# Last dilation regrouped: four taps summed on GpSimd, two taps added singly, the third S plane accumulated at ten pieces, twelve constant matmuls

## The chip, the cores and the metric

The kernel runs on one core of a Trainium2 chip. Times are device microseconds of the whole execution. The kernel before takes 332.55 us (median of 3 runs, 331.61 to 334.92). In the profile, PE is TensorE's matmuls, PEld its weight loads, DVE is VectorE, ACT ScalarE, POOL GpSimd, SP the engine that issues transfers.

## The reference, cut to what matters

Input x has 4 images of 128 channels, 32 by 32. After a normalization over channels, a 1x1 convolution to 32 channels gives xd. Then four branches, one for each dilation d in (1, 4, 8, 12):

```python
f = softmax(conv2d(xd, w_cat, dil=d, pad=d), axis=1)   # 9 filters per pixel
xp = pad(xd, d)
out = 0
for i in range(3):
    for j in range(3):
        out += xp[:, :, i*d:i*d+H, j*d:j*d+W] * f[:, k:k+1]; k += 1
```

The concatenation of xd and the four branches goes through a 1x1 convolution (w_scale2), a group normalization and ReLU, another 1x1 convolution with normalization and ReLU, and is added to x. A mixture of experts over the 4096 tokens (8 experts, the top 2 of each token) follows. The change touches only the four branches and their 1x1 convolution.

## The kernel before, in words

The four images of 32 channels lie side by side on 128 partitions, 1024 pixels along the free side. A dilation has nine taps, and a tap's product is xd, shifted, times the filter of that tap. Its useful area is what the shift leaves of the plane: for dilation 12 the centre has 1024 pixels, an edge tap 640, a corner tap 400. A product over 512 elements is cut into two pieces; there are 68 pieces, 18 in each of the first three dilations (0 to 53), 14 in the fourth (54 to 67).

For each piece g, TensorE copies the filter row to all channels of an image (`spread`, L1287) into one of three PSUM banks; VectorE multiplies (L893). So `spread(g)` waits for product g - 3. The 1x1 convolution is linear, so products may be summed before it. `PLAN` (L321) gives each tap a kind, `TAP` (L322) its number:

- S: the centre, written into the S plane (SUM2). s: written into a ring of three buffers, from which GpSimd adds it into the S plane (L503). VectorE waits before an s product for the add of the third-last one (L882).
- D: written into the D plane (SUM1). E: written into a buffer of its own, and added into the D plane by VectorE itself (L900) right behind its product.
- P: accumulated by TensorE directly from its buffer.

`accumulate` (L1290, matmul on L1303) adds a plane or a P product through the 1x1 weights into PSUM banks 6 and 7, one matmul for each half image. A float32 matmul of this kind leaves two records. `ACCUMULATE` (L363 to L373) gives each its place, as a count of pieces: D at seven pieces behind the start of the E tap, P at three, the S plane 14 pieces behind the start of the dilation's last tap, and 4 for the last dilation. It is sorted by that count, and TensorE issues at step g first `spread(g)`, then what stands at g, then the turning of logits and filters of the next dilation (L1258, L1269). The softmax of the next dilation runs on VectorE between products (L854 to L869), ScalarE copies logits and turned filters (L624, L640). The first piece of a dilation waits for its filters' copy.

After the last accumulation VectorE takes statistics of both banks (L905): the first half waits for all accumulations but the last, the second for all. `keep_busy(n, b)` (L1233) issues n constant fp16 matmuls of 512 columns into bank b, whose results nobody reads; the kernel calls it at several places, not in the loop over pieces.

The piece numbers of the fourth dilation before: 54, 55 centre (S); 56, 57 tap 3 (P); 58, 59 tap 5 (s); 60, 61 tap 7 (P); 62 tap 2 (s); 63, 64 tap 1 (D); 65 tap 6 (s); 66 tap 8 (P); 67 tap 0 (E).

Of the kernel before, what the change touches and what calls it, by code (L numbers as in the profile page):

```python
# [39 lines left out]
ND = len(DILS)  # L40
HALF = HW // 2
RH = HH // 2
PT = HW // P
# [75 lines left out]
def build(nc, x, small, c16, experts, out):  # L119
    ctx = ExitStack()  # L120
    with ctx:
        def sb(name, shape, dt=F32):
            return ctx.enter_context(nc.sbuf_tensor(name, shape, dt))
# [84 lines left out]
        at = sb("at", [P, 4, NJ])  # L208
# [23 lines left out]
        def k16_(name):  # L232
            a, b = C16[name]
            return k16[:, a:b]

        def bank(i, n=512):
            return PS[:, i, 0:n]
# [4 lines left out]
        def plane(v, w=WW):  # L242
            return v.rearrange("p (h w) -> p h w", w=w)

        def reach(d, k, r0=0, r1=HH):

            oy, ox = DILS[d] * (k // 3 - 1), DILS[d] * (k % 3 - 1)
            return max(r0, -oy), min(r1, HH - oy), max(0, -ox), min(WW, WW - ox)

        def seen(t, d, k, part_):  # L250

            oy, ox = DILS[d] * (k // 3 - 1), DILS[d] * (k % 3 - 1)
            a, b, c, e = part_
            return t[:, a + oy:b + oy, c + ox:e + ox]

        def pieces(d, k):

            a, b, c, e = reach(d, k)
            if (b - a) * (e - c) <= HALF:
                return [(a, b, c, e)]  # L260
            mid = (a + b + 1) // 2
            return [(a, mid, c, e), (mid, b, c, e)]
# [55 lines left out]

        PLAN = ('SsDssEsss', 'SsDssEsss', 'SsDssEsss', 'SPsPsDsPE')  # L321
        TAP = 3 * ((4, 3, 1, 5, 7, 0, 2, 6, 8),) + ((4, 3, 5, 7, 2, 1, 6, 8, 0),)  # L322
        LOGIT_TAP = (4, 3, 5, 1, 7, 0, 2, 6, 8)
        CENTRE = KK // 2
        NPR = ND * KK
        PIECES = [(n, part_) for n in range(NPR) for part_ in pieces(n // KK, TAP[n // KK][n % KK])]
        NPIECES = len(PIECES)
        BEGIN = [[m for m, _ in PIECES].index(n) for n in range(NPR)] + [NPIECES]
        assert all(BEGIN[d * KK] == 2 * d * KK for d in range(ND))

        def region(d, k):

            a, b, c, e = reach(d, k)
            return lambda v: plane(v)[:, a:b, c:e]
# [6 lines left out]
        def of_kind(kinds, n):  # L341

            return sum(1 for m in range(n) if PLAN[m // KK][m % KK] in kinds)

# [5 lines left out]
        def product_buffer(n):  # L350
            d, kind = n // KK, PLAN[n // KK][n % KK]
            return {"S": SUM2[:, d % 2, :], "D": SUM1[:, d % 2, :], "E": OWN, "s": RING[:, of_kind("s", n) % 3, :],
                    "P": DIRECT[:, of_kind("P", n) % 2, :]}[kind]
# [3 lines left out]
        TOP = 3  # L357
        SOFTMAX_STEPS = (0, 1, 2, 3, 4, 6)
        FILTERS_AT = 2 * TOP + 8
        LOGITS_AT = (8, 9, 9, 10, 11, 12, 12, 13, 14)  # L360
        FIRST_FILTERS_AFTER = 5

        ACCUMULATE = []  # L363
        for n in range(NPR):
            d, kind = n // KK, PLAN[n // KK][n % KK]
            for h in range(2):
                if kind == "E":
                    ACCUMULATE.append((BEGIN[n] + 7 + h, d, "D", h))
                if kind == "P":
                    ACCUMULATE.append((BEGIN[n] + 3 + h, d, n, h))  # L370
                if n % KK == KK - 1:
                    ACCUMULATE.append((BEGIN[n] + h + (14 if d < ND - 1 else 4), d, "S", h))
        ACCUMULATE.sort(key=lambda a: a[0])  # L373

        def accumulated(d, what):

            return 2 + [a[1:] for a in ACCUMULATE].index((d, what, 1))
# [113 lines left out]
        def _(pool):  # L491
# [3 lines left out]
            for d in range(ND):  # L495
                for n in range(d * KK, (d + 1) * KK):
                    if PLAN[d][n % KK] == "s":
                        pool.wait_ge(prod_done, BEGIN[n + 1])
                        if of_kind("s", n) > of_kind("s", d * KK):
                            pool.wait_ge(ring_used, of_kind("s", n))  # L500
                        k = TAP[d][n % KK]
                        total = region(d, k)(SUM2[:, d % 2, :])
# [280 lines left out]
        def _(dve):  # L783
# [89 lines left out]
            for n in range(NPR):  # L873
                d, k = n // KK, n % KK
                buffer = product_buffer(n)
                kind = PLAN[d][k]
                if kind in "SD" and d >= 2 and kind in PLAN[d - 2]:
                    dve.wait_ge(acc_done, accumulated(d - 2, kind))
# [4 lines left out]
                if kind == "E" and of_kind("E", n):  # L883
                    dve.wait_ge(own_used, of_kind("E", n))
                tap, done = TAP[d][k], 0
                for g in range(BEGIN[n], BEGIN[n + 1]):
# [326 lines left out]
        def _(pe):  # L1213
# [19 lines left out]
            def keep_busy(n, b):  # L1233

                for _ in range(n):
                    nc.tensor.matmul(bank(b), k16_("ident"), k16_("sel")[:, 0:HALF], start=True, stop=True)  # L1236

            def logits(d, tap):

                if tap == 0 and d >= 1:  # L1240
                    pe.wait_ge(log_done, 2 * d)
                k = LOGIT_TAP[tap]
                for h in range(2):
                    part_ = a, b, c, e = reach(d, k, h * RH, (h + 1) * RH)
                    for i, t in enumerate(XP):
                        last = nc.tensor.matmul(plane(PS[i * (P // 2):(i + 1) * (P // 2), h, :])[:, a - h * RH:b - h * RH, c:e],  # L1246
                                                WCB[:, k, d, :],
                                                seen(t, d, k, part_), start=(tap == 0), stop=(tap == KK - 1))
                if tap == KK - 1:
                    last.then_inc(logit_done, 1)  # L1250

            def turn_logits(d, i):

                if i % (PT // 2) == 0:
                    pe.wait_ge(log_done, 2 * d + 1 + (i > 0))
                    if d >= 1:
                        pe.wait_ge(ftc_done, d)
                last = nc.tensor.matmul(PS[:, 5, i * B * KK:(i + 1) * B * KK], LOG[:, d % 2, i * P:(i + 1) * P],  # L1258
                                        prm_("fold"), start=True, stop=True)
                if i == PT - 1:  # L1260
                    last.then_inc(tlog_done, 1)

            def turn_filters(d):

                pe.wait_ge(fhl_done, d + 1)
                w = 2 * B * KK
                for i in range(PT):
                    b = LOWER_FILTERS_BANK if d == 0 and i >= PT // 2 else 5
                    last = nc.tensor.transpose(PS[0:w, b, i * (P // 2):(i + 1) * (P // 2)].bitcast(F16),  # L1269
                                               FHL[:, d, :, :].rearrange("p a b -> p (a b)")[:, i * w:(i + 1) * w],  # L1270
                                               k16_("ident"))
                    if d == 0 and i == PT // 2 - 1:
                        last.then_inc(upper_ft_done, 1)
                last.then_inc(ft_done, 1)

            def spread(g):

                n, (a, b, c, e) = PIECES[g]
                d, k, h = n // KK, n % KK, g - BEGIN[n]
                if k == 0 and d == 0:  # L1280
                    pe.wait_ge(ftc_done if h else upper_ftc_done, 1)
                elif k == 0 and h == 0:
                    pe.wait_ge(ftc_done, d + 1)
                if g >= 3:
                    pe.wait_ge(prod_done, g - 2)
                tap = TAP[d][k]
                nc.tensor.matmul(bank(FB_BANK[g % 3], (b - a) * (e - c)), k16_("sel")[0:8 * KK, tap * P:(tap + 1) * P],  # L1287
                                 plane(FT[0:8 * KK, d, :])[:, a:b, c:e], start=True, stop=True).then_inc(fb_done, 1)

            def accumulate(d, what, h):  # L1290
# [7 lines left out]
                else:  # L1298
                    pe.wait_ge(prod_done, BEGIN[what + 1])
                    k, source = TAP[d][what % KK], product_buffer(what)  # L1300
                a, b, c, e = reach(d, k, h * RH, (h + 1) * RH)
# [26 lines left out]
            for tap in range(KK):  # L1328
                logits(1, tap)
                if tap == FIRST_FILTERS_AFTER:  # L1330
                    turn_filters(0)

            for g in range(ACCUMULATE[-1][0] + 1):
                if g < NPIECES:
                    spread(g)
                for at, d, what, h in ACCUMULATE:
                    if at == g:
                        accumulate(d, what, h)
                d, at = divmod(g, 2 * KK)
                if d + 1 < ND and at < PT:  # L1340
                    turn_logits(d + 1, at)
                if d + 1 < ND and at == FILTERS_AT:
                    turn_filters(d + 1)
                for tap in range(KK):
                    if d + 2 < ND and LOGITS_AT[tap] == at:
                        logits(d + 2, tap)

            keep_busy(12, 5)

# [188 lines left out]
```

## Time and profile before

| | us |
|---|---|
| median of 3 runs | 332.55 |
| profiled execution | 334.31 |
| its span, first to last instruction | 332.5 |
| TensorE busy in the span | 281.2 |
| VectorE, ScalarE, GpSimd busy | 166.0, 148.6, 181.2 |
| mean granted TensorE clock | 0.89 |

The busy times are averages over stages. The stage of the four dilations lasts from about 35 to 95 us of the span; the experts from about 150 to 300 us. The granted clock is given as a share of 2.4 GHz, and 0.50 is the lower level, 1.2 GHz. Only the profiled execution has times of single instructions.

### The profile page before, as it was taken

The numbers are of one execution on the slowest core, as the hardware profiler recorded it, in microseconds if no ns is written. First come the engines' busy times: TensorE is split into PE (matmuls) and PEld (weight loads), VectorE is DVE, ScalarE is ACT, GpSimd is POOL, SyncE is SP. The second block draws the span as 40 slices with busy tenths as digits, with TensorE's granted clock in tenths as the row PEclk, the third lists the DMA queues.
The fourth block names the chain that finished last, engine by engine and source line by source line (L and its number), as shares of the span: only waits on it lengthen the run. The fifth ranks groups of instructions, "written<-read, shape, count | busy, mean of one in ns | idle before, by whom it ended". The sixth has DMA issues, their size and how long they took to land.

```text
span 332.5 us, 4681 instructions
## 1 busy us (share of the span) xinstructions
PE 281.2 (85%) x1471; PEld 204.8 (62%) x1471; DVE 166.0 (50%) x427; ACT 148.6 (45%) x352; POOL 181.2 (55%) x190
## 2 busy tenths in 40 slices
PE   3999999879895966559999999999999999992063
PEld 0245535344432766248998888888888888881042
DVE  2473786998847785889572111121121232212096
ACT  2742311121025684486845555554455533451182
POOL 3000267597600220677847777777777777765171
PEclk9999957995997795769999999999999999997555
DMA  7200000000000025293535656666566655630685
GB/s 293 82 3 0 2 0 0 0 2 0 0 2 2 0 85 217 57 349 116 170 95 170 183 174 185 197 205 200 177 186 207 205 181 183 181 114 32 238 345 190
DMA packets 13768, 41.79 MB, mean 126 GB/s; under 512 B 3121, under 2 KB 3121, under 8 KB 13745
## 3 DMA queue, kind: packets, MB, share of 16 engines
q1 hardware_dynamic: 8640, 29.52, 26.7%
q0 software_dynamic: 4096, 8.40, 8.2%
q10 hardware_dynamic: 1008, 3.59, 2.7%
q8 instruction: 12, 0.20, 0.3%
q14 instruction: 12, 0.09, 0.1%
HBM read 32.05 MB, written 9.44 MB: 125 GB/s over the span
## 4 chain that ended last, share of the span: by engine, by line
PE 69%; DVE 15%; ACT 6%; DMA 5%; issue 3%; POOL 1%; DVEq 0%; SPq 0%; POOLq 0%; ACTq 0%
PE PS L1441 21%; PE PS L1452 20%; PE PS L1303 5%; PE PS L1287 4%; PE PS L1246 3%; DMA X<-x 3%; PE PS L1369 3%; DVE PRF L1199 2%; DVE PRF L893 2%; PE PS L1408 2%; PE PS L1430 2%; PE PS L1463 2%; ACT SCR L687 2%; DMA SCR<-expert_rows 1%; PE PS L1258 1%
## 5 line engine op out<-in xcount | busy, mean ns | idle before, releaser
L722 ACT ACTIVATE MV<-PS,WE 128x256 f32<-128x256 f32 x156 | 61.1, 474 | 57.5 <-PE PS L1441 57.5
L1441 PE MATMUL PS<-SCR,WE 128*128 (+1 forms) x312 | 75.5, 386 | 0.0
L547 POOL DMA_INDIRECT expert_rows<-RX,dsti x64 | 62.5, 977 | 22.2 <-issue 18.0
L1452 PE MATMUL PS<-MV,WE 128*128 128x256 f32 x312 | 73.8, 380 | 0.0
L503 POOL TENSOR_TENSOR PRF<-PRF 128x992 f32<-128x992 f32 (+7 forms) x21 | 37.8, 1800 | 49.5 <-DVE PRF L893 48.4
L1452 PEld LDWEIGHTS PS<-MV,WE 128*128 128x128 f32 x312 | 59.0, 190 | 7.7
L1441 PEld LDWEIGHTS PS<-SCR,WE 128*128 128x128 f32 x312 | 57.3, 193 | 6.8 <-issue 0.2
L540 POOL DMA_INDIRECT RX<-token_rows,dsti x46 | 45.1, 981 | 17.4 <-issue 17.4
L1159 DVE TENSOR_SCALAR PRF<-PS,WE 128x256 f32 x30 | 14.5, 485 | 71.2 <-PE PS L1452 70.8
L893 DVE TENSOR_TENSOR PRF<-RX,PS 128x512 f32<-128x512 f32 (+9 forms) x63 | 34.3, 583 | 8.5 <-PE PS L1287 8.4
L540 POOL DMA_INDIRECT RX<-first_token_rows,dsti x18 | 20.1, 1114 | 17.9 <-DVE dsti L1033 11.6
L1287 PE MATMUL PS<-FT,k 72*128 72x512 f16 (+7 forms) x68 | 24.6, 390 | 3.8 <-DVE PRF L893 3.4
L1169 DVE COPY RX<-PS 128x256 f32<-128x256 f32 x28 | 11.8, 422 | 30.1 <-DMA expert_rows<-RX,dsti 14.6
L1501 PE MATMUL PS<-prm,PRF 128*128 128x128 f32 x32 | 8.4, 432 | 17.3 <-DVE PRF L1199 17.2
L1236 PE MATMUL PS<-k 128*128 128x512 f16 x63 | 17.5, 438 | 2.3 <-ACT PRF L658 2.3
L1369 PE MATMUL PS<-RG,X 128*128 128x136 f32 x64 | 13.7, 343 | 5.8 <-ACT RX L677 4.0
L1303 PE MATMUL PS<-PRF,W2B 128*128 128x512 f32 (+4 forms) x32 | 18.2, 672 | 0.0
L1501 PEld LDWEIGHTS PS<-prm,PRF 128*128 128x128 f32 x32 | 5.7, 217 | 19.8 <-DVE PRF L1199 16.7
L1287 PEld LDWEIGHTS PS<-FT,k 72*128 72x128 f16 x68 | 7.5, 112 | 16.8 <-DVE PRF L893 10.3
L716 ACT ACTIVATE SCR<-PS 128x256 f32<-128x256 f32 x32 | 12.2, 382 | 9.4 <-PE PS L1430 9.4
L1369 PEld LDWEIGHTS PS<-RG,X 128*128 128x128 f32 x64 | 11.3, 241 | 7.6 <-issue 4.3
L778 ACT ACTIVATE MV<-SCR,gates 128x128 f32<-128x128 f32 x32 | 9.8, 388 | 12.2 <-DMA SCR<-expert_rows 11.0
(244 smaller groups left out, 364.1 us busy)
## 6 DMA issues: line engine op xcount, KB each, us to landing
WE<-experts SPq DMA_DIRECT2D x39, 514.5 KB, 3.6
token_rows<-SCR SPq DMA_DIRECT2D x4, 512.0 KB, 4.4
SCR<-expert_rows SPq DMA_DIRECT2D x4, 512.0 KB, 8.1
SCR<-expert_rows ACTq DMA_DIRECT2D x4, 512.0 KB, 8.4
out<-PRF SPq DMA_DIRECT2D x8, 256.0 KB, 2.1
X<-x ACTq DMA_DIRECT2D x2, 512.0 KB, 6.2
X<-x SPq DMA_DIRECT2D x2, 512.0 KB, 8.1
first_token_rows<-SCR SPq DMA_DIRECT2D x2, 512.0 KB, 2.6
```

The lines of the kernel that those rows point to most:

```text
L503: nc.gpsimd.tensor_tensor(total, total, compact(product_buffer(n), d, k), ALU.add).then_inc(ring_used, 1)
L540: nc.gpsimd.indirect_dma_start(GX[:, q % NR, :], None, xra if q < QA else xr, bass.IndirectOffsetOnAxis(ap=dsti[:, 0, q:q + 1].bitcast(U32 ...
L547: nc.gpsimd.indirect_dma_start(yr, bass.IndirectOffsetOnAxis(ap=dsti[:, 1, q:q + 1].bitcast(U32), axis=0), YS[:, q % NR, :], None).then_in ...
L722: last = nc.scalar.activation(GF[:, j % 2, c * STEP:(c + 1) * STEP], first_layer(j, c), ACT.Gelu, bias=part(j, "b1")[:, c:c + 1])
L893: nc.vector.tensor_tensor(plane(buffer[:, done:done + size], e - c), seen(XD, d, tap, PIECES[g][1]), plane(bank(FB_BANK[g % 3], size), e - ...
L1159: nc.vector.tensor_scalar(YTA[:, bass.ds(s, STEP)], second_layer(j), part(j, "b2"), None, ALU.add).then_inc(yt_done, 1)
L1236: nc.tensor.matmul(bank(b), k16_("ident"), k16_("sel")[:, 0:HALF], start=True, stop=True)
L1287: nc.tensor.matmul(bank(FB_BANK[g % 3], (b - a) * (e - c)), k16_("sel")[0:8 * KK, tap * P:(tap + 1) * P], plane(FT[0:8 * KK, d, :])[:, a:b ...
L1303: nc.tensor.matmul(plane(bank(6 + h))[:, a - h * RH:b - h * RH, c:e], W2B[:, 1 + d, :], compact(source, d, k)[:, a - top:b - top, :], star ...
L1369: last = nc.tensor.matmul(to, X[:, t * P:(t + 1) * P], RG[:, :], start=True, stop=(b < B // 2))
L1441: last = nc.tensor.matmul(first_layer(j, c), part(j, "w1")[:, c * P:(c + 1) * P], columns, start=True, stop=True)
L1452: last = nc.tensor.matmul(second_layer(j), part(j, "w2")[:, c * C:(c + 1) * C], GF[:, j % 2, c * STEP:(c + 1) * STEP], start=(c == 0), sto ...
```

## The change

```diff
-        PLAN = ('SsDssEsss', 'SsDssEsss', 'SsDssEsss', 'SPsPsDsPE')
-        TAP = 3 * ((4, 3, 1, 5, 7, 0, 2, 6, 8),) + ((4, 3, 5, 7, 2, 1, 6, 8, 0),)
+        PLAN = ('SsDssEsss', 'SsDssEsss', 'SsDssEsss', 'SssssDEPP')
+        TAP = 3 * ((4, 3, 1, 5, 7, 0, 2, 6, 8),) + ((4, 3, 5, 2, 6, 1, 0, 7, 8),)
...
+        FILL_AT = range(PT, 2 * TOP + 8)
...
                 if kind == "E":
-                    ACCUMULATE.append((BEGIN[n] + 7 + h, d, "D", h))
+                    ACCUMULATE.append((BEGIN[n] + (7 if d < ND - 1 else 4) + h, d, "D", h))
...
                 if n % KK == KK - 1:
-                    ACCUMULATE.append((BEGIN[n] + h + (14 if d < ND - 1 else 4), d, "S", h))
+                    ACCUMULATE.append((BEGIN[n] + h + (14, 14, 10, 4)[d], d, "S", h))
...
                 for tap in range(KK):
                     if d + 2 < ND and LOGITS_AT[tap] == at:
                         logits(d + 2, tap)
+                if d == ND - 2 and at in FILL_AT:
+                    keep_busy(2, 0)
```

The fourth dilation's pieces become: 54, 55 centre (S); 56, 57 tap 3 (s); 58, 59 tap 5 (s); 60 tap 2 (s); 61 tap 6 (s); 62, 63 tap 1 (D); 64 tap 0 (E); 65, 66 tap 7 (P); 67 tap 8 (P). The two taps that are added singly are 7, an edge, and 8, a corner. GpSimd gets four taps of this dilation instead of three; TensorE's accumulation of tap 3 goes. The third dilation's S plane is accumulated at steps 62 and 63 instead of 66 and 67. The fourth's D plane moves from steps 74 and 75 to 68 and 69; behind `spread(67)` the order is D first half, tap 7 first half, D second, tap 7 second, tap 8 first, S first, tap 8 second, S second. `FILL_AT` is steps 8 to 13 of the third dilation, pieces 44 to 49, with two constant matmuls of 512 columns into bank 0 at each.

## Rows read from the trace of the kernel before

**Rows 1.** The page: shares of the chain that ended last, and granted clock by slices
```profile
PEclk9999957995997795769999999999999999997555
PE 69%; DVE 15%; ACT 6%; DMA 5%; issue 3%; POOL 1%; DVEq 0%; SPq 0%; POOLq 0%; ACTq 0%
```
**Rows 2.** The chain in order of time, 65 to 95 us: start, us, what
```profile
65.51 0.64 PE PS L1269 x8
...
76.03 1.71 PE PS L1303 x2
...
77.98 1.71 PE PS L1303 x2
...
79.92 0.85 PE PS L1269 x8
...
83.42 0.69 DVE PRF L893
...
90.01 4.43 PE PS L1303 x14
...
94.54 0.71 DVE st L905
```
**Rows 3.** Windows: stretch, its length, busy us by engine, PEclk, DMA
```profile
72.00:74.00 2.00, 0.74 (x3) 0.26 (x3) 1.78 (x5) 0.45 (x1) 2.00 (x2) 1.00 0.00 0
74.00:76.00 2.00, 1.01 (x4) 0.50 (x4) 2.00 (x5) 0.00 (x0) 1.86 (x2) 0.71 0.00 0
...
80.00:82.00 2.00, 2.00 (x14) 1.57 (x13) 1.40 (x4) 1.02 (x1) 1.63 (x2) 0.58 0.00 0
82.00:84.00 2.00, 1.65 (x7) 0.59 (x5) 1.51 (x3) 0.00 (x0) 1.86 (x2) 1.00 0.00 0
```
**Rows 4.** Timeline of VectorE: start, us, instruction, count, idle before it
```profile
75.47 0.87 DVE L866 SCALAR_TENSOR_TENSOR FE<-FE,mx 128x288 f32<-128x288 f32 x1
...
77.10 1.52 DVE L900 TENSOR_TENSOR PRF<-PRF 128x576 f32<-128x576 f32 x1
78.55 0.47 DVE L869 TENSOR_TENSOR FHL<-FE,FHL 128x288 f16<-128x288 f32 x1
78.92 0.81 DVE L893 TENSOR_TENSOR PRF<-RX,PS 128x288 f32<-128x288 f32 x2
...
81.05 1.18 DVE L893 TENSOR_TENSOR PRF<-RX,PS 128x288 f32<-128x288 f32 x3 [0.57 <-PE PS L1287]
...
84.82 0.88 DVE L893 TENSOR_TENSOR PRF<-RX,PS 128x320 f32<-128x320 f32 x2
...
87.02 0.96 DVE L893 TENSOR_TENSOR PRF<-RX,PS 128x400 f32<-128x400 f32 x2
...
90.72 0.86 DVE L900 TENSOR_TENSOR PRF<-PRF 128x400 f32<-128x400 f32 x1
```
**Rows 5.** Timeline of GpSimd, 76 to 91 us, the same columns
```profile
76.16 1.85 POOL L503 TENSOR_TENSOR PRF<-PRF 128x768 f32<-128x768 f32 x1
79.80 1.42 POOL L503 TENSOR_TENSOR PRF<-PRF 128x576 f32<-128x576 f32 x1 [1.79 <-DVE PRF L893]
81.59 2.94 POOL L503 TENSOR_TENSOR PRF<-PRF 128x576 f32<-128x576 f32 x2 [0.37 <-DVE PRF L893]
85.77 1.54 POOL L503 TENSOR_TENSOR PRF<-PRF 128x640 f32<-128x640 f32 x1 [1.24 <-DVE PRF L893]
87.66 1.02 POOL L503 TENSOR_TENSOR PRF<-PRF 128x400 f32<-128x400 f32 x1 [0.35 <-DVE PRF L893]
...
90.54 0.61 POOL L530 COPY RX<-k 128x512 f16<-128x512 f16 x1
```
**Rows 6.** Timeline of TensorE: a wait at piece 45, and constant matmuls
```profile
73.07 0.34 PE L1287 MATMUL PS<-FT,k 72*128 72x384 f16 x1 [0.76 <-DVE PRF L893]
...
94.27 2.75 PE L1236 MATMUL PS<-k 128*128 128x512 f16 x12
...
101.97 1.31 PE L1236 MATMUL PS<-k 128*128 128x512 f16 x3 [2.29 <-ACT PRF L658]
```

## The prediction
> **What bounds the kernel now.** The page's chain of waits says TensorE holds 69% of the chain and the line of granted clocks has dips [rows 1]. That is an average over stages, so I read only the stage the change touches, from the end of the third dilation (72 us of the span) to the statistics of the second normalization (95 us). The stage has nothing running beside it that could absorb a delay, so what its end moves, the kernel's end moves.
>
> The chain in order of time [rows 2] shows two bottlenecks. The first is at 76 to 81 us: TensorE accumulates the two halves of the second dilation's S plane in 1.71 us each, then turns the fourth dilation's filters in 0.85 us. The windows [rows 3] say why that is long: in 72 to 74 us TensorE was busy for 0.74 of 2.00 us, within 74 to 76 its granted clock fell to the lower level (1.2 GHz), and it came back within 80 to 82. The same turning took 0.64 us at the full clock at 65.5 us [rows 2]. The second is the tail: from 90.01 us TensorE works for 4.43 us without a break, then VectorE's last statistics start at 94.54 [rows 2].
>
> What the tail's 4.43 us hold follows from the order list in the code: half of the third dilation's S plane (512 columns), tap 8 (320 + 80), the S plane of the fourth (512 + 512), its D plane (128 + 512): 2576 columns in 14 records, so 1.72 ns a column. VectorE's add of tap 0 (90.72, 0.86 us [rows 4]) ends at 91.58, while TensorE has 2.9 us left, of which the D plane is the last 1.1: the add is hidden today.
>
> **The change, step by step**, on the profiled execution's clock.
>
> *Twelve constant matmuls*, two after each of pieces 44 to 49. Twelve of this kind in a row took 2.75 us, 0.23 each, at the full clock, and three took 1.31 us, 0.44 each, in a stretch with the clock mostly low [rows 6]. Two per piece are 0.46 us; TensorE's wait for a product there is 0.76 us at piece 45 [rows 6], so the pairs before 75.6 us fit into waits. They fill what was the thin stretch, so I take the clock as kept (below for the other case). Then: spread of piece 48 at 75.6, S half 0.88 (512 columns at 1.72 ns), pair 0.46, spread 0.2, S half 0.88, pair 0.46: 78.5. The turning waits for VectorE's split, which ends at 79.02 [rows 4], and takes 0.64: 79.70, where before it ended at 80.78 [rows 2]. ScalarE's copy, 1.0 us, ends at 80.75, and the spreads of pieces 50 to 53 come without the present 0.57 us wait [rows 4]. Piece 54 starts at 81.4 and piece 55, behind half of the third D plane (512 columns) on TensorE, at 82.2, where it was 83.42 [rows 2]. **Gain so far 1.2 us** on VectorE. With no clock change it would be 0, and if the clock stays low although the pairs are there, they cost (a rival, below).
>
> *Four taps summed by GpSimd.* The fourth dilation's pieces come in the order centre, 3, 5, 2, 6, 1, 0, 7, 8, and taps 3, 5, 2, 6 go to the ring of three buffers. The product of tap 6 (piece 61) takes the buffer of tap 3, so VectorE waits for GpSimd's add of tap 3. This is the step that I think decides. GpSimd's adds of the third dilation start at 79.80 (1.42 us), and follow each other with some 0.12 us between [rows 5]. The first is bound by pieces 48 and 49, whose products end at 79.73 [rows 4] in a stretch where VectorE never waits; a faster TensorE doesn't bring it forward. With its successors fed early: 79.80 to 81.22, to 82.76, to 84.28, and then tap 3, 640 elements, 1.54 us [rows 5]: done at **85.94**. VectorE, which has pieces 55 to 60 behind it at 85.2, waits 0.8 us. So 0.8 of the 1.2 are lost again. Without the clock's gain the add of tap 3 starts at 84.97 and ends at 86.5, so the clock is worth 0.55 here.
>
> From 86.0: piece 61 0.52, pieces 62 and 63 0.44 each, piece 64 0.56 (their pairs take 0.88 and 0.96 us [rows 4]): 87.96.
>
> *The add of tap 0* (400 elements) now stands between pieces 64 and 65, ahead of the last three products on VectorE, and is no longer hidden. Its price is not its row of 0.86 us alone. All such adds with work on GpSimd beside them end one run length after GpSimd's record ends: 576 elements began at 77.10, GpSimd's ended at 78.01, the add at 78.62, so 0.61 us or 1.06 ns an element; 400 elements began at 90.72, GpSimd's copy ended at 91.15, the add at 91.58, 0.43 us [rows 4, 5]. Lower bound 0.43, upper 0.43 + 1.54. Here GpSimd has tap 5 from 86.06 to 87.60 and tap 2 from 87.72 to 88.74, so an add issued at 88.00 ends at 89.17: **1.17 us**. Pieces 65 and 66 then end at 90.12.
>
> *S plane of the third dilation at ten pieces*: its halves, 0.88 each, stand behind the spreads of pieces 62 and 63, at 84.9 and 86.0. GpSimd's third-dilation adds are done at 84.28, so TensorE doesn't wait. Queued behind them are the spreads of 63 and 64; 64 is out at 87.1 and VectorE wants it at 87.4. Cost 0; if GpSimd were later by over 0.6 us, it would be paid one for one. The two matmuls of tap 3 (2 x 320 columns, 1.1 us) leave TensorE.
>
> *The tail.* Tap 7's first half waits for piece 66, so it starts at 90.17. From it on there are 512 (tap 7), 512 + 128 (rest of D and tap 7), 320, 512, 80, 512 columns: 2576 in 14 records, the same 4.43 us as today, by coincidence: the earlier S plane took 512 columns out, and the late taps bring them back. End 94.60 against 94.44: **+0.16 us**. Issue and memory traffic: no DMA is added or moved; POOL's next work, the iota copy and token sums, is wanted much later.
>
> The sum: 334.31 us (span 332.5 and 1.8 around) becomes 334.5. The profiled execution is 1.8 above the median of the runs shown, 332.55, so in that measure 332.7; I say **332.7**.
>
> Beside this, the Trainium skill (page "SBUF — State Buffer", section "Who interferes with whom") holds that a VectorE instruction with two inputs in SBUF and a GpSimd one that reads SBUF exclude each other for a whole instruction. By it the add pays for the GpSimd add it meets, 1.17 us as taken from the rows; by its own row of 0.86 alone the sum would be 0.3 less, 334.2.
>
> **Rivals.**
> 1. *The add loses to GpSimd's queue.* GpSimd has the add of tap 6 queued behind that of tap 2. If it goes first, VectorE's add waits 1.15 us more, to 90.3, and the tail ends 1.3 us later than today: 333.9. Against it: VectorE's 288-element scaling at 75.47 ended at 76.34 [rows 4], though GpSimd's next add is recorded from 76.16 [rows 5]; it slipped in between. Chance 0.12. By the Trainium skill (same page and section) whichever of the two issues first gets the port; that would hand it to the queued add only if GpSimd issues it ahead of a VectorE instruction that is already waiting.
> 2. *The clock falls all the same at 74.8 us.* Then a pair costs 0.88, and the two pairs between the S plane halves and the turning of the filters put it 1.7 later than today, against nothing gained: tap 3's add at 88.2, and the tail 2.4 later: 335.0. For it: the clock fell with waits of only 0.76 us, so it takes little. Against it: with the pairs TensorE is about as busy as in 82 to 86. Chance 0.10.
> 3. *The slower end: the clock falls in the tail.* From 87.1 to 90.2 TensorE now has three spreads and one matmul of 128 columns, about what it had in 72 to 74.8 before its clock fell [rows 3]. If the 4.43 us run at the lower level throughout they take 8.9: +4.6 with the 0.16, so 337.1, slower. From 3.1 us of full-clock work done at the lower level on, it is over 1%; a fall of part of it gives +1 to +2. Against it: S plane halves until 86.9 and the tail after 90.2 leave a gap of the same length at most. Chance 0.12, of which 0.04 for more than 1%.
> 4. *Faster.* The add of tap 0 meets no GpSimd add (0.43), or GpSimd's adds are dispatched closer together: P7 starts at 89.4, -0.6 us: 331.9. If the thin stretch falls away for the ring too, -1.2: 331.3. Chance 0.16.
> 5. *It doesn't do what it says*: the order of accumulation is only another order of the same columns; with no clock change and no ring wait that is 332.5. It is inside the range and I give it no chance apart.
>
> **How the numbers follow.** The forecast has 0.50, the rivals 0.12, 0.10, 0.12, 0.16. The three runs of before lie between 331.61 and 334.92, so a median of the same kernel may move by about 1. The low end is rival 4 less that scatter's lower side, 330.7; the upper end is rival 2's 335.0. About 1% (3.3 us) is what a measurement of this kernel can tell from no change: only rival 3's full form reaches it above (0.04). Below, rival 4 would need the later dips of the clock [rows 1] to fall shorter too, which 0.04 of its 0.16 allows for, and 0.01 for the same the other way. Chances: faster 0.04, within 1% 0.91, slower 0.05.
>
> **What would show it.** The granted clock at 1.00 from 72 to 84 us, and the filter turning at 0.64: the first step. An idle VectorE of 0.5 to 1 us before piece 61 with GpSimd's adds back to back: the ring. L900 at about 1.2 us and before the last three products: the add. L1303 x14 of about 4.4 us before the last statistics: the tail. The prediction fails if VectorE never waits at piece 61, if the tail is not preceded by tap 7's product, or if TensorE's clock in the tail is below 1.00.

## The result, and the profile after

The changed kernel takes 336.27 us (median of 10 runs, 333.36 to 337.95); the kernel before took 332.53 in 10 runs beside it (329.25 to 335.57). The ratio is 1.0122, 95% interval 1.008 to 1.0164: slower by 2.7 to 5.5 us. The forecast was 332.7, no change, with a range up to 335.0. The forecast was wrong. An interval of a ratio, here and below, leaves out executions more than 1.5% above the fastest of the same kernel, while medians and means take all of them.

The profiled execution took 335.22 us, its span is 333.4. The profiles of this kernel start their stage at different times in each execution, because TensorE's clock falls at varying places in the first two dilations, where the code is the same. So I compare stages from a mark of their own: the start of the fourth softmax (VectorE's reduce of the turned logits, 72.10 us in the profile of before, 71.18 after), to the start of the last statistics. That is 22.44 us before, 24.37 after: **+1.93 us**. From the last statistics to the end of the span it is 237.96 and 237.85: nothing.

The chain in order of time of the changed kernel (start, us, what), where the last two lines answer to the last two of [rows 2]:

```profile
84.38 0.86 PE PS L1304 x2
...
85.38 0.86 PE PS L1304 x2
...
89.07 6.39 PE PS L1304 x14
...
95.55 0.71 DVE st L906
```

The tail again has fourteen records and 2576 columns, and takes 6.39 us instead of 4.43. Its windows (stretch, length, busy time of PE, PEld, DVE, ACT, POOL with the number of instructions, granted clock, DMA) tell why:

```profile
84.00:86.00 2.00, 1.95 (x7) 0.86 (x7) 1.52 (x5) 0.00 (x0) 1.86 (x2) 1.00 0.00 0
86.00:88.00 2.00, 1.05 (x5) 0.29 (x3) 1.79 (x3) 0.00 (x0) 1.71 (x3) 1.00 0.00 0
88.00:90.00 2.00, 1.42 (x4) 0.80 (x5) 1.50 (x4) 0.00 (x0) 1.66 (x2) 0.85 0.00 0
90.00:92.00 2.00, 2.00 (x4) 0.81 (x3) 0.00 (x0) 0.00 (x0) 0.00 (x0) 0.50 0.00 0
92.00:94.00 2.00, 2.00 (x7) 1.21 (x6) 0.00 (x0) 0.00 (x0) 0.00 (x0) 0.80 0.00 0
```

TensorE is busy for 1.05 of 2.00 us in 86 to 88, then its clock falls to 1.2 GHz just after the tail begins and comes back in 92 to 94. In the kernel before, the same place had TensorE busy for 3.73 of 4.00 us, and the clock stayed at 1.00:

```profile
86.00:88.00 2.00, 1.73 (x7) 0.68 (x6) 1.79 (x4) 0.00 (x0) 1.65 (x2) 1.00 0.00 0
88.00:90.00 2.00, 2.00 (x10) 1.23 (x9) 1.51 (x3) 0.00 (x0) 1.12 (x2) 1.00 0.00 0
```

This is the third rival, in its partial form.

VectorE's timeline (start, us, instruction, count, idle before it) shows that the rest went nearly as costed:

```profile
80.73 0.69 DVE L894 TENSOR_TENSOR PRF<-RX,PS 128x512 f32<-128x512 f32 x1 [0.27 <-PE PS L1288]
81.74 2.76 DVE L894 TENSOR_TENSOR PRF<-RX,PS 128x512 f32<-128x512 f32 x6 [0.32 <-PE PS L1288]
84.98 1.37 DVE L894 TENSOR_TENSOR PRF<-RX,PS 128x400 f32<-128x400 f32 x3 [0.48 <-POOL PRF L504]
86.52 0.57 DVE L894 TENSOR_TENSOR PRF<-RX,PS 128x400 f32<-128x400 f32 x1 [0.18 <-PE PS L1288]
87.12 1.09 DVE L901 TENSOR_TENSOR PRF<-PRF 128x400 f32<-128x400 f32 x1
88.14 1.35 DVE L894 TENSOR_TENSOR MV<-RX,PS 128x320 f32<-128x320 f32 x3
```

Read with 0.92 us taken off the prediction's times (this execution's mark is that much earlier): piece 55 at 81.74 (81.3 forecast), the wait for the ring ends at 84.98 (85.0), the add of tap 0 starts at 87.12 (87.1) and takes 1.09 (1.17), tap 7's first half starts on TensorE at 89.07 (89.25).

### The profile page after: what moved, and what is told of

Same layout as the page of the kernel before. It is cut to its first block, busy times and chain, and to the rows that moved or that the text cites. A ratio compares the mean times of both kernels' runs of the same rounds, so it can differ in the third digit from the quotient of the medians.

```text
span 333.4 us, 4699 instructions
## 1 busy us (share of the span) xinstructions
PE 281.0 (84%) x1479; PEld 203.1 (61%) x1479; DVE 166.3 (50%) x427; ACT 148.7 (45%) x352; POOL 183.1 (55%) x191
## 4 chain that ended last, share of the span: by engine, by line
PE 70%; DVE 13%; ACT 7%; DMA 5%; issue 3%; POOL 1%; DVEq 0%; SPq 0%; POOLq 0%; ACTq 0%
PE PS L1444 21%; PE PS L1455 20%; PE PS L1304 5%; PE PS L1288 4%; PE PS L1247 3%; DMA X<-x 3%; PE PS L1372 3%; DVE PRF L894 3%; DVE PRF L1200 2%; PE PS L1411 2%; PE PS L1433 2%; PE PS L1466 2%; ACT SCR L688 2%; DMA SCR<-expert_rows 1%; PE PS L1237 1%
## 5 line engine op out<-in xcount | busy, mean ns | idle before, releaser
L504 POOL TENSOR_TENSOR PRF<-PRF 128x992 f32<-128x992 f32 (+7 forms) x22 | 39.4, 1797 | 46.4 <-DVE PRF L894 44.4
L894 DVE TENSOR_TENSOR PRF<-RX,PS 128x512 f32<-128x512 f32 (+7 forms) x65 | 34.6, 579 | 4.8 <-PE PS L1288 4.3
L1288 PE MATMUL PS<-FT,k 72*128 72x512 f16 (+7 forms) x68 | 23.2, 360 | 2.7 <-DVE PRF L894 1.9
L1237 PE MATMUL PS<-k 128*128 128x512 f16 x75 | 22.4, 447 | 2.3 <-ACT PRF L659 2.3
L1237 PEld LDWEIGHTS PS<-k 128*128 128x128 f16 x75 | 8.1, 112 | 14.5 <-issue 6.1
L1304 PE MATMUL PS<-PRF,W2B 128*128 128x512 f32 (+4 forms) x32 | 16.1, 587 | 0.8 <-DVE PRF L901 0.8
```

What stands on the lines that cost most here:

```text
L504: nc.gpsimd.tensor_tensor(total, total, compact(product_buffer(n), d, k), ALU.add).then_inc(ring_used, 1)
L894: nc.vector.tensor_tensor(plane(buffer[:, done:done + size], e - c), seen(XD, d, tap, PIECES[g][1]), plane(bank(FB_BANK[g % 3], size), e - ...
L1304: nc.tensor.matmul(plane(bank(6 + h))[:, a - h * RH:b - h * RH, c:e], W2B[:, 1 + d, :], compact(source, d, k)[:, a - top:b - top, :], star ...
```

## The experiments

Sixteen runs were made, in four groups, each group on one chip with executions of the kernel before among them. Theories A, B and C are set out in the first expectation, D in that of before_c. "Stage" is mark to last statistics, "tail" the last unbroken L1303 (or its successor's) work in the chain, both from the one profile of each. The last two columns are medians with the number of runs.

| kernel | stage us | tail us | its median (n) | before beside it (n) |
|---|---|---|---|---|
| before, profile shown ahead | 22.44 | 4.43 | | |
| changed kernel, first | 24.37 | 6.39 | 336.27 (10) | 332.53 (10) |
| no_fill | 25.01 | 6.39 | 336.32 (6) | 333.88 (29) |
| fill_only | 21.07 | 4.43 | 332.46 (12) | 333.88 (29) |
| s10_only | 22.95 | 3.84, 2064 columns | 334.13 (12) | 333.88 (29) |
| tail_fill | 22.36 | 4.70 | 333.98 (12) | 333.88 (29) |
| before_again | 22.47 | 4.43 | 333.34 (6) | 332.13 (11) |
| after_again | 24.34 | 6.39 | 337.63 (6) | 332.13 (11) |
| s14 | 24.48 | 7.03, 18 records | 335.24 (6) | 332.13 (11) |
| tap3_ring | 20.98 | 4.65 | 333.66 (6) | 332.13 (11) |
| before_c | 22.24 | 4.43 | 334.83 (1) | 334.36 (23) |
| after_c | 24.28 | 6.39 | 334.52 (1) | 334.36 (23) |
| direct0 | 24.30 | 5.42, 20 records | 333.87 (13) | 334.36 (23) |
| early_fill | 21.05 | 4.43 | 334.56 (12) | 334.36 (23) |
| before_d | 22.46 | 4.43 | 333.80 (12) | 333.86 (35) |
| after_d | 24.27 | 6.39 | 336.92 (12) | 333.86 (35) |
| fill_again | 21.36 | 4.43 | 331.76 (12) | 333.86 (35) |
| tail_only | 24.12 | 4.68, 16 records | 333.31 (13) | 333.86 (35) |

The times of one kernel scatter over 2 to 10 us, so a median of 6 to 12 runs is good to about 1 us, and the stage in the profile, which repeated within 0.3 us for the three kernels profiled more than once, is the finer instrument. For after_d, with two unusually short executions (331.15, 332.57) among twelve, the ratio rests on four of them and is 0.9992 (0.9938 to 1.0047), no difference, while the medians are 3.1 us apart. The other comparisons of the changed kernel agree that it is slower: 1.0122 at first, 1.0151 (1.0084 to 1.0218) for after_again.

**no_fill** takes the constant matmuls out of the changed kernel.

```diff
-                if d == ND - 2 and at in FILL_AT:
-                    keep_busy(2, 0)
```

> The changed kernel without the twelve constant matmuls at pieces 44 to 49. Theory A (regrouping leaves TensorE thin ahead of the tail, its clock falls there, some 2 us): still slow, 335.5 to 337, and the tail's 2576 columns take 5.5 to 8.9 us instead of 4.43. Theory B (the constant matmuls themselves cost, by standing ahead of the S plane halves): back to before, 332 to 333. Theory C (the wait for the ring and the add of tap 0 are longer than costed): 334 to 336 with a tail of 4.4 us at clock 1.00 and VectorE idle of over 1 us before piece 61.

Measured: ratio 1.0165 (1.0095 to 1.0234), stage 25.01, tail 6.39:

```profile
84.07 0.86 PE PS L1304 x2
...
85.07 0.86 PE PS L1304 x2
...
88.66 6.39 PE PS L1304 x14
...
95.14 0.71 DVE st L906
```

The loss stays without the constants, so theory B falls. The fall in the tail belongs to the regrouping. The constants are worth 0.6 us in the changed kernel (25.01 against 24.37).

**fill_only** puts the constants alone into the kernel before (the same two lines added there, and `FILL_AT`).

> The kernel before with the twelve constant matmuls alone. Theory A: 331.3 to 332.5, at most 1.2 us faster, since the tail before is dense. Theory B: 334 to 336, slower by most of what the change lost. Theory C: as A.

Measured: stage 21.07, 1.4 us shorter than before, with clock 1.00 from 70 to 98 us. Ratio 0.9999 (0.9951 to 1.0047), so by the ratio no faster; the median is 1.4 below. Theory B falls a second time.

**s10_only** moves the third dilation's S plane alone.

```diff
-                    ACCUMULATE.append((BEGIN[n] + h + (14 if d < ND - 1 else 4), d, "S", h))
+                    ACCUMULATE.append((BEGIN[n] + h + (14, 14, 10, 4)[d], d, "S", h))
```

> The kernel before with the third dilation's S plane at ten pieces alone. Theories A and B: the 1024 columns leave the stretch before the tail; 331 to 332.5, the tail begins with tap 8 and is 0.9 us shorter. Theory C: if GpSimd is late, TensorE waits at step 62 and it is 333 to 334.

Measured: ratio 1.0051 (1.0 to 1.0102), stage 22.95. The tail is 0.6 us shorter, not 0.9, and begins later; the stage is 0.5 longer, not shorter. The expectation missed by 1 us. In the old order of taps TensorE still has taps 3 and 7 to accumulate at steps 59 to 64, so the halves (84.58 and 85.58 us) and tap 7's first half (86.44) stand in front of the spread of piece 64, and VectorE waits 1.30 us for it:

```profile
87.64 1.03 DVE L893 TENSOR_TENSOR PRF<-RX,PS 128x320 f32<-128x320 f32 x2 [1.30 <-PE PS L1287]
```

That this wait is the whole of the miss was not tested apart.

**tail_fill** keeps the whole change and adds ten constants in the thin stretch.

```diff
+                if 9 <= g - 2 * KK * (ND - 1) <= 13:
+                    keep_busy(2, 0)
```

> The changed kernel with two more constant matmuls at each of steps 63 to 67, in TensorE's thin stretch ahead of the tail (ten of them, 2.2 us at the full clock). Theory A: clock 1.00 in the tail, the 2576 columns in 4.43 us, 2 us faster than the changed kernel, 333.5 to 334.8. Theories B and C: no gain, 336 or more, since they are added work and no wait is shortened.

Measured: stage 22.36, 2.0 us under the changed kernel; median 2.3 under its first one and under no_fill's, which ran beside it; ratio to before 1.0051 (1.0009 to 1.0094). Two lines of its chain and its windows of one us:

```profile
88.80 4.70 PE PS L1304 x14
...
93.59 0.71 DVE st L906
```
```profile
87.00:88.00 1.00, 1.00 (x7) 0.51 (x6) 0.99 (x2) 0.00 (x0) 0.86 (x2) 1.00 0.00 0
...
90.00:91.00 1.00, 1.00 (x5) 0.57 (x4) 0.00 (x0) 0.00 (x0) 0.00 (x0) 1.00 0.00 0
```

Work that nobody needs makes the kernel 2 us faster, since it keeps the clock for the work that follows. That is theory A. Against fill_only, at the same clock of 1.00 throughout, the regrouping still costs 1.29 us (22.36 against 21.07). Of this, 0.27 lies in the tail itself (4.70 against 4.43; I have not traced it). The rest I put down to the ring wait and the add of tap 0, which theory C named, and which the prediction had priced (1.2 gained, 0.16 net); no run takes them apart.

**before_again, after_again**: both kernels once more.

> The kernel before once more, for a second profile and more times. The stretches of low clock lie elsewhere in each execution (from the first product to the fourth softmax 34.2 us in the profile of the changed kernel, 36.8 in that of before, where the code is the same), so I expect its time within 330 to 335.5 again, its tail of 4.43 us at clock 1.00 in any case, and 22.0 to 23.0 us from the fourth softmax to the last statistics.

> The changed kernel once more. Theory A (its clock falls ahead of or in the tail in nearly every execution): the tail takes 5.5 to 6.4 us again and 24 to 25.5 us pass from the fourth softmax to the last statistics; 335.5 to 337. Rival (the fall in the first profile was chance): a tail of 4.4 us and a time below 334.5.

Measured: 22.47 with a tail of 4.43, and 24.34 with a tail of 6.39. The fall in the tail isn't chance. The first line is from the chain of before_again, the second from that of after_again:

```profile
88.15 4.43 PE PS L1304 x14
```
```profile
88.09 6.39 PE PS L1305 x14
```

**s14** moves the S plane back to fourteen pieces in the changed kernel (`(14, 14, 14, 4)[d]`).

> The changed kernel with the third dilation's S plane back at fourteen pieces, so its two halves (0.86 us each) stand at steps 66 and 67, in TensorE's thin stretch ahead of the tail, instead of 62 and 63. Theory A: useful work does what the ten constant matmuls did: clock 1.00 in the tail, 4.4 us, 22 to 22.8 us from the fourth softmax to the last statistics, 333 to 334.5. If the thin stretch is not the cause: 335.5 to 337, or later still by the 0.9 us that the halves delay the spread of piece 67.

Measured: stage 24.48, median 335.24, ratio 1.0082 (1.0018 to 1.0146); no cure. TensorE's timeline and windows of s14:

```profile
88.92 0.31 PE L1288 MATMUL PS<-FT,k 72*128 72x320 f16 x1 [0.17 <-DVE PRF L894]
90.24 1.25 PE L1288 MATMUL PS<-FT,k 72*128 72x400 f16 x3 [1.00 <-DVE PRF L894]
91.28 1.91 PE L1304 MATMUL PS<-PRF,W2B 128*128 128x512 f32 x2
```
```profile
88.00:90.00 2.00, 0.96 (x3) 0.29 (x3) 1.26 (x3) 0.00 (x0) 1.86 (x3) 0.91 0.00 0
90.00:92.00 2.00, 1.76 (x4) 0.80 (x5) 1.97 (x5) 0.00 (x0) 1.86 (x2) 0.50 0.00 0
```

The halves stand behind the thin stretch, not in it: with them gone from steps 62 and 63, TensorE waits 1.00 us before 90.24 and the clock has already fallen. The two halves then run at the lower level and the end is no earlier. My expectation had put them in the wrong place; that the fall follows the thin stretch is what it adds.

**tap3_ring**: the kernel before with the constants and one tap more for GpSimd.

```diff
-        PLAN = ('SsDssEsss', 'SsDssEsss', 'SsDssEsss', 'SPsPsDsPE')
+        PLAN = ('SsDssEsss', 'SsDssEsss', 'SsDssEsss', 'SssPsDsPE')
```

> The kernel before with the twelve constant matmuls and tap 3 of the last dilation given to the ring (plan SssPsDsPE), all else in the order of before; the add of tap 0 stays last, under TensorE's work. If the wait for the ring and the place of the add are what the regrouping costs (1.3 us at equal clock), this has the gain without them: 1.1 us of TensorE's work ahead of the tail goes, the tail keeps 4.43 us at clock 1.00; 20 to 21 us from the fourth softmax to the last statistics, 331 to 332. Rival: TensorE gets thin here too, its clock falls in the tail, and it is 333 to 335.

Measured: stage 20.98, only 0.09 under fill_only, clock 1.00 in the tail of 4.65 us; ratio to before 1.0055 (1.0001 to 1.0108). The 640 columns less on TensorE bring nothing, since TensorE then waits for VectorE's products (six spreads from 83.60 to 85.9 us, one for each product). The time, 333.66, missed the expected 331 to 332. From the last statistics to the end its profile has 239.12 us, 1.2 more than the profile of before (the sixteen runs lie between 237.3 and 239.1); I can't tell why. So it is not a version to keep.

**before_c, after_c**: one profiled execution each.

> The kernel before, a third profile. Theory D: before's own stage comes in two kinds, 22.45 us from the fourth softmax to the last statistics where its clock falls behind piece 44 (both profiles so far) and 21.1 where it does not (as with the constant matmuls), and the changed kernel always pays the fall in its tail; that is why the times differ by more than the 1.9 us of the profiles. This profile then shows 21.0 to 21.2 or 22.4 to 22.5, nothing between but by a fall that begins late. Rival: always 22.4, and the rest lies behind the stage.

> The changed kernel, a third profile. Theory A and D: the tail's 2576 columns take 6.4 us again, 24.3 us from the fourth softmax to the last statistics. Rival: a profile with a tail of 4.43 us, which would make the fall a matter of chance.

Measured: 22.24 and 24.28. The clock fell in the stage of before a third time, so theory D has no profile for it.

**direct0**: tap 0 accumulated by TensorE instead of added by VectorE.

```diff
-        PLAN = ('SsDssEsss', 'SsDssEsss', 'SsDssEsss', 'SssssDEPP')
+        PLAN = ('SsDssEsss', 'SsDssEsss', 'SsDssEsss', 'SssssDPPP')
...
+                if kind == "D" and d == ND - 1:
+                    ACCUMULATE.append((BEGIN[n] + 7 + h, d, "D", h))
...
+                if 9 <= g - 2 * KK * (ND - 1) <= 12:
+                    keep_busy(2, 0)
```

> The changed kernel with its constant matmuls ahead of the tail (two at each of steps 63 to 66) and tap 0 accumulated by TensorE from its own buffer instead of added by VectorE (plan SssssDPPP, the fourth D plane at steps 69 and 70). If the add of tap 0 on VectorE's path costs its 0.94 to 1.36 us, tap 7's first half starts 0.9 us earlier and the tail has 128 columns more: 21.5 to 22.0 us from the fourth softmax to the last statistics, where tail_fill has 22.36. If the add is not on the path: 22.3 or more, by the 400 columns (0.7 us) that TensorE gets.

Measured: stage 24.30, ratio 0.9971 (0.9935 to 1.0006). The profile doesn't answer the question, because in it the clock fell earlier, as the S plane's halves began:

```profile
85.78 1.68 PE L1306 MATMUL PS<-PRF,W2B 128*128 128x512 f32 x2
...
87.51 1.92 PE L1306 MATMUL PS<-PRF,W2B 128*128 128x512 f32 x2
```
```profile
86.00:88.00 2.00, 2.00 (x4) 0.76 (x3) 1.23 (x4) 0.00 (x0) 1.86 (x2) 0.50 0.00 0
```
VectorE then waits 1.88 us for a spread behind them. The price of the add alone stays unmeasured by an experiment; it is read off the timelines, 1.09 us in the first profile of the changed kernel and 1.36 in after_again.

**early_fill** is fill_only with one constant more at each of the first eight steps of three dilations.

```diff
+                if d < ND - 1 and at < PT:
+                    keep_busy(1, 0)
```

> The kernel before with the twelve constant matmuls and one more at each of the first eight steps of the first three dilations. If the scatter of all kernels comes from the clock falling in the first two dilations (34.2 to 40.6 us from the first product to the fourth softmax), fewer falls: that stretch at 34.2 to 36, and 330 to 331.5 against 332.5 for the constant matmuls alone. Rival: the clock falls all the same, since the stretch at steps 8 to 14 stays as it is, and the added work costs up to 1 us: 332.5 to 333.5.

Measured: ratio 1.0007 (0.9984 to 1.0029), median 334.56, 37.8 us from the first product to the mark. The clock fell all the same, within 50 to 54 us. So the rival holds, and its price was set too low: 334.56 against 332.5 to 333.5. One thing the expectation didn't ask: the twelve executions lie within 2.1 us, those of fill_only and fill_again over 6.6 and 4.7. The constants may narrow the scatter while they cost 2 us or more; one profile can't show it.

**before_d, after_d, fill_again, tail_only**, on one chip. fill_again is fill_only once more; tail_only is no_fill with the ten constants of tail_fill.

> The kernel before, on the chip of the three next runs. Three profiles of it had its clock fall behind piece 44 (22.2 to 22.5 us from the fourth softmax to the last statistics), so theory D as first put has no profile for it. Here again 22.2 to 22.5 if the fall is the rule, 21.1 if there are executions without it. Its mean time is the base for the sums below.

> The changed kernel beside it. By the stage in the profiles: 24.3 us again, and a mean 1.9 us over that of before_d. By the times so far: 3 to 4 us over it. If 3 to 4 again with a profile of 24.3 and of 237.9 behind it, the rest lies in executions that no profile shows, and stays open.

> The kernel before with the twelve constant matmuls alone, again. By the profiles (21.1 against 22.4 us) it is 1.3 us faster than before_d; if before's executions mostly lack the fall, it is the same within 0.5 us, and the changed kernel is 3.3 us over both.

> The changed kernel without its twelve constant matmuls, with the ten ahead of the tail. From no_fill's profile (25.0 us) less the fall in the tail (1.96): 23.0 to 23.1 us from the fourth softmax to the last statistics, tail of 4.4 to 4.7 us at clock 1.00; a mean of 0.6 us over before_d and 1.9 under no_fill's distance from it. If the tail's fall were not the constants' doing: 25 us.

Measured: the means of the runs are 333.62 (before_d), 336.18 (after_d), 331.70 (fill_again) and 334.03 (tail_only), with standard errors of 0.36, 0.66, 0.42 and 0.70. The stages are 22.46, 24.27, 21.36 and 24.12. So after_d is 2.6 us over before_d, with an error of 0.75, where the stage says 1.8; and fill_again is 1.9 under before_d (error 0.55), where the stage says 1.1. Had most executions of before lacked the fall, as theory D has it, the two would agree within 0.5; that they don't speaks against it. The four tail records, in the order before_d, after_d, fill_again, tail_only:

```profile
90.11 4.43 PE PS L1306 x14
```
```profile
90.15 6.39 PE PS L1307 x14
```
```profile
87.02 4.43 PE PS L1305 x14
```
```profile
95.64 4.68 PE PS L1304 x16
```

tail_only has its tail at the full clock, but its stage is 24.12, not 23.0: in this profile the clock fell at the S plane's halves, and VectorE waited for the spread of piece 64:

```profile
90.50 1.91 PE L1304 MATMUL PS<-PRF,W2B 128*128 128x512 f32 x2
92.21 1.06 PE L1237 MATMUL PS<-k 128*128 128x512 f16 x2
```
```profile
93.57 0.57 DVE L894 TENSOR_TENSOR PRF<-RX,PS 128x400 f32<-128x400 f32 x1 [2.34 <-PE PS L1288]
```

So constants ahead of the tail cure the fall in the tail, but the regrouped order has another thin stretch before, at steps 56 to 61. A fall behind it stands in two profiles, this one (1.1 us over the expected stage) and direct0's, which had the twelve constants too; the one profile of tail_fill had none.

## Why the prediction was wrong, by its own steps

**The constant matmuls.** Forecast: the clock kept, 1.2 us gained on VectorE, all but 0.55 of it lost again at the ring. fill_only and fill_again have stages 1.4 and 1.1 us shorter; in the changed kernel they are worth 0.6 (no_fill). But in the first profile of the changed kernel the clock did fall in spite of them:

```profile
72.00:74.00 2.00, 1.84 (x6) 0.66 (x6) 1.88 (x6) 0.44 (x1) 1.86 (x2) 0.58 0.00 0
74.00:76.00 2.00, 2.00 (x7) 1.06 (x6) 2.00 (x5) 0.51 (x1) 1.86 (x2) 0.56 0.00 0
```

That is the second rival's condition, in one profile of four. Its price, a tail 2.4 us later, was not paid: the stage is 24.37, against 24.34, 24.28 and 24.27 with clock 1.00 there. The ring takes it up. VectorE's wait for it was 0.48 us here and 0.75 in after_again, and it ended 13.80 and 13.77 us behind the mark.

**The ring.** Forecast: tap 3's add done at 85.94, a wait of 0.8 us. It came 0.06 us from there, with a wait of 0.48, as piece 60 ended later.

**The add of tap 0.** Forecast 1.17 us, measured 1.09 in the first profile, 1.36, 1.34 and 1.33 in the other three, so the closeness of the first is partly luck; the tail began 17.8 to 17.9 us behind the mark in all four. GpSimd's add beside it was recorded from 86.76 to 87.78, and VectorE's add ended 0.43 later, at 88.21; GpSimd's next, from 87.93, took 1.17 us instead of 1.02:

```profile
86.76 1.02 POOL L504 TENSOR_TENSOR PRF<-PRF 128x400 f32<-128x400 f32 x1
...
87.93 1.17 POOL L504 TENSOR_TENSOR PRF<-PRF 128x400 f32<-128x400 f32 x1
```

So the first rival, an add that loses to GpSimd's queue, did not happen. That the two block each other is what the Trainium skill (page "SBUF — State Buffer", section "Who interferes with whom") states for a VectorE instruction with two inputs in SBUF; the trace agrees, in both directions.

**The S plane at ten pieces.** Forecast: cost 0, and that is the step with the first fault. It asked only whether TensorE would wait for GpSimd. Its queue was costed (piece 64 waits 0.18 us for its spread), its clock was not. It did not ask what had filled TensorE ahead of the tail in the kernel before: both halves of tap 7, then the first half of the S plane.

```profile
87.15 1.12 PE PS L1303 x2
...
88.42 0.22 PE PS L1303 x2
...
88.98 0.86 PE PS L1303 x2
```

In the changed kernel the S plane's halves stand where tap 3's matmuls stood, and tap 7, now among the last taps, is in the tail. s14 shows that putting the halves back doesn't cure. Nor is either step enough alone: in s10_only, with the halves moved, and in tap3_ring, with tap 3's matmuls gone, the clock stayed at 1.00. That leaves the place of tap 7, by itself or with them; this is argued, as no run moves tap 7 alone.

**The tail.** Forecast 4.43 us: the term that failed. It measured 6.39, 1.96 more, in five profiles of five with the regrouping and without constants ahead of the tail (the changed kernel four times, and no_fill); s14's fell too. With the clock at 1.00 the whole regrouped stage takes 22.4 us (tail_fill, its ten constants and a tail of 4.70 included), which is the forecast's no change. The third rival named the place, the mechanism and the partial size (+1 to +2), but gave it 0.12. Its argument against, that the gap was "of the same length at most" as dense work on both sides, was no argument: [rows 3] had already shown the clock falling where TensorE's waits were at most 0.76 us each and it was busy for 0.74 of 2.00. The new stretch had 1.05 of 2.00 with waits of 0.44, 0.79 and 0.31. I saw that likeness and then weighed it at one in eight. The Trainium skill (page "TensorE: Matmul & The Clock Gate", section "A second HAM failure mode: psum-queue depth-cycling") tells of a kernel whose clock swings because TensorE idles briefly and often between groups of matmuls; the trace agrees: no single wait in these two stretches was over 0.79 us.

**From the stage to the whole.** The stage explains 1.9 us. The first comparison says 2.7 to 5.5, the same-chip means of the last group 2.6 with an error of 0.75, the group with after_again more (its median is 5.5 above that of the executions beside it and 4.3 above before_again's, from 6 runs). What lies beyond 1.9 is open: the profiles show nothing of it behind the stage, theory D found no profile, and scatter from the clock's falls in the first two dilations (34.2 to 40.7 us from the first product to the mark, in kernels with the same code there) is large enough for part of it. Another candidate is the fall at the S plane's halves that direct0 and tail_only show: if some executions of the changed kernel have it too, they would be longer, but none of its four profiles does. The forecast's median could not be trusted to 1 us for the same reason, and its range took one scatter of about 1.

A version that may be ahead of both kernels is the kernel before with the twelve constant matmuls alone: medians of 332.46 and 331.76 against 333.88 and 333.86 beside them, stage 1.1 to 1.4 us shorter. The ratios, 0.9999 (0.9951 to 1.0047) and 0.9983 (0.9939 to 1.0027), do not exclude no difference. The means of the last group do (1.9 us, error 0.55). Yet tap3_ring, with a stage as short, was not faster than before.

## What to carry to other kernels

Before work is moved off TensorE, ask what clock the work behind it will have: here a stretch with several short waits cost 2 us in the dense stretch that followed, though that stretch held as many columns as before (2576). Where a row of the same trace shows the clock falling behind a stretch much like the new one, take that as the case to plan for, not as a distant rival. And a gain ahead of a chain on another engine (here GpSimd's ring) passes through only in part.

## What the runs showed of the hardware that was not expected

- Twelve constant matmuls did not always hold the clock (0.58 in 72 to 74 us in the first profile of the changed kernel, 1.00 in the other three).
- The time of whole executions of the kernel before varies by 6 us (329.3 to 335.7, and once 337.7). In the profiles of these kernels the clock was down for 3 to 27 us ahead of the mark; early_fill's constants did not stop it.
- The same add of 400 elements on VectorE took 0.60, 0.94, 1.09 and 1.36 us (tail_only, tail_fill, and the changed kernel twice), by what GpSimd was doing beside it.
